# GpSimd multiplies the comparison of a partition's 34 keys by the triangle, at the head of its step

### Which function is being tuned?

```python
# 6250 nodes, 200000 edges sorted by dst, D = 128
def L0(x, edge_index, edge_attr, ...):          # one message layer
    row, col = edge_index
    ef = concatenate([x[row], x[col], edge_attr], axis=-1)
    h = relu(batchnorm(ef @ W1 + b1))
    msgs = h @ W2 + b2
    out = segment_sum(msgs, row) / (counts + 1)[:, None]
    return out + x
def L1(x, W0, b0, W1, b1, W2, b2, edge_index):  # three graph convolutions
    ...                                         # h = h @ W; sum of h[src] * norm by dst; + b; relu
x = layernorm(x + L0(x, ...))
x = layernorm(x + L1(x, ...))
```

### What was edited?

VectorE no longer multiplies the comparison by the triangle. It signals that the comparison is written; GpSimd waits for that signal as the first thing in its step, multiplies in place, and signals VectorE, which waits for it ahead of the first addition. VectorE's eight products now follow one another. One semaphore is new (`same_ready`), one that is used up by then carries the second signal (`xT_in`), and an unused one is dropped.

```diff
@@ pool_1, step @@
+                        if bkt:
+                            put(pool, S["same_ready"], s + 1)
+                            nc.gpsimd.tensor_tensor(sel[:, :, B:SEL, :], sel[:, :, B:SEL, :], earlier, ALU.mult).then_inc(S["xT_in"], 1)
                         if a_:
@@ dve_1, step @@
-                    LINKS = 11
+                    LINKS = 9
...
-                            same = mark(V.tensor_tensor(sel[:, :, B:SEL, :], key_2[:].unsqueeze(1).to_broadcast(dims), pairs.to_broadcast(dims), ALU.is_equal))
+                            V.tensor_tensor(sel[:, :, B:SEL, :], key_2[:].unsqueeze(1).to_broadcast(dims), pairs.to_broadcast(dims), ALU.is_equal).then_inc(S["same_ready"], 1)
                             dve.wait_ge(S["hot_ready"], s + 1)
                             if not (isinstance(s, int) and s == 0):
                                 dve.wait_ge(S["prod_used"], s)
-                            for f in range(4):
-                                product(f)
-                            after(same)
-                            counted = mark(V.tensor_tensor(sel[:, :, B:SEL, :], sel[:, :, B:SEL, :], earlier, ALU.mult))
-                            for f in range(4, 8):
+                            for f in range(8):
                                 last = product(f)
                             last.then_inc(S["prod_ready"], 1)
                             dve.wait_ge(S["based"], s + 1)
                             selected = mark(V.tensor_tensor(sel[:, :, 0:B, :], hot_p, base_2[:].unsqueeze(1).to_broadcast([P, TG, B, 2]), ALU.mult))
                             if st_:
                                 stat(0)
-                            after(counted)
+                            dve.wait_ge(S["xT_in"], s + 17)
                             after(selected)
                             first = mark(V.tensor_tensor(sel[:, :, 0:41, :], sel[:, :, 0:41, :], sel[:, :, 42:83, :], ALU.add))
```

More of the change, by code:

```diff
@@ L131, in general_path @@
         step = sem("step")
-        outputs = sem("outputs")
         LOADS = 0
@@ L553, in build @@
         one_col = sb("one_col", [P, 1]); zero_col = sb("zero_col", [P, 1]); pid1 = sb("pid1", [P, 1]); deg_all = sb("deg_all", [P, B]); in_degree = sb("in_degree", [P, B])
-        S = {n: sem(n) for n in """src_in attr_in const_in weights_in xT_in dv dve_start pe_start ints_done fields_done attr_hi rec_out proj_ready p_done q_done hi res mid low
+        S = {n: sem(n) for n in """src_in attr_in const_in weights_in xT_in dv dve_start pe_start same_ready ints_done fields_done attr_hi rec_out proj_ready p_done q_done hi res mid low
              hot_ready base_ready based orank_ready prod_ready prod_used cells_ready turned rows_ready hsd_ready hsd_used t_read
```

### Where does the old version spend its time?

How to read it: one execution, slowest core, us unless ns; L and a number is a source line. 1 busy time by engine, 2 the same in 40 slices (tenths; PEclk the granted TensorE clock), 3 DMA queues, 4 the chain that set the end, 5 groups by cost and what they waited for, 6 DMA issues and landing times.

```text
span 4243.2 us, 98090 instructions
## 1 busy us (share of the span) xinstructions
PE 3771.9 (89%) x39213; PEld 2618.3 (62%) x39213; DVE 2796.8 (66%) x4158; ACT 1247.6 (29%) x2294; POOL 538.2 (13%) x396
## 2 busy tenths in 40 slices
PE   3398888888889599999999999964699999999998
PEld 3266656666566488888888888853344444444444
DVE  5899999999999388887888888868411111111112
ACT  3133333333333255554555455531000000000000
POOL 0034545444444100000000000000000000000000
PEclk7699999999999799999999999985799999999999
DMA  5122222222223533333333334330466656656664
GB/s 188 56 82 78 84 89 78 82 78 90 83 79 105 126 132 124 130 125 121 131 124 131 114 131 131 125 114 0 139 194 197 198 190 198 199 167 226 207 207 138
DMA packets 411083, 550.87 MB, mean 130 GB/s; under 512 B 181958, under 2 KB 347562, under 8 KB 404074
## 3 DMA queue, kind: packets, MB, share of 16 engines
q1 hardware_dynamic: 404234, 540.96, 40.0%
q10 hardware_dynamic: 6624, 6.42, 0.4%
HBM read 437.76 MB, written 109.56 MB: 129 GB/s over the span
## 4 chain that ended last, share of the span: by engine, by line
PE 63%; DVE 25%; issue 8%; DMA 2%; SPq 1%; ACT 1%; DVEq 1%; POOL 0%; ACTq 0%; POOLq 0%
PE py L1525 27%; PE ph L1264 9%; PE ph L1266 9%; PE pSum L1280 9%; DVE prod_raw L1063 7%; DVE ring_raw L1034 7%; PE ph L1260 3%; PE pY L827 1%; DVE q L1118 1%; DVE q L1113 1%; DMA q_dram<-q3st 1%; PE pbk L867 1%; DMA deg_dram<-deg_all 1%; PE pg L1513 1%; DVE rank L1136 1%
## 5 line engine op out<-in xcount | busy, mean ns | idle before, releaser
L1525 PE MATMUL py<-ring_raw,p 128*128 128x512 bf16 (+1 forms) x3822 | 784.3, 367 | 11.2 <-DMA ring_raw<-at_dram 9.3
L1264 PE MATMUL ph<-p,prod_raw 128*128 (+1 forms) x7056 | 780.4, 219 | 5.1 <-issue 5.1
L1266 PE MATMUL ph<-q,prod_raw 128*128 128x128 bf16 x7056 | 780.7, 220 | 0.0
L1525 PEld LDWEIGHTS py<-ring_raw,p 128*128 128x128 bf16 x3822 | 362.3, 98 | 424.7 <-issue 12.3
L1314 ACT ACTIVATE x<-ph 128x512 bf16<-128x512 f32 x588 | 352.1, 599 | 674.7 <-PE ph L1266 674.7
L1386 DVE SCALAR_TENSOR_TENSOR ring_raw<-ph,x 128x512 f32<-128x512 f32 x588 | 404.9, 689 | 210.1 <-ACT x L1314 207.7
L1260 PE MATMUL ph<-wvb,x 128*128 128x128 bf16 x2352 | 515.4, 219 | 17.1 <-DVE prod_raw L1374 17.1
L1264 PEld LDWEIGHTS ph<-p,prod_raw 128*128 128x128 bf16 x7056 | 493.7, 98 | 44.7 <-issue 5.6
L827 PE MATMUL pY<-p,ring_raw 128*128 128x384 bf16 x2401 | 499.4, 330 | 1.9 <-POOL ring_raw L766 1.9
L1280 PE MATMUL pSum<-x,ring_raw 128*128 128x384 bf16 x2401 | 499.1, 327 | 0.3 <-DVE x L1391 0.3
L1266 PEld LDWEIGHTS ph<-q,prod_raw 128*128 128x128 bf16 x7056 | 495.2, 98 | 0.0
(11 more groups left out here) (262 smaller groups left out, 4545.2 us busy)
## 6 DMA issues: line engine op xcount, KB each, us to landing
ring_raw<-at_dram SPq DMA_DIRECT2D x252, 896.0 KB, 4.8
prod_raw<-lrow_dram SPq DMA_DIRECT2D x147, 768.0 KB, 4.2
at_dram<-ring_raw SPq DMA_DIRECT2D x49, 1568.0 KB, 5.6
prod_raw<-lrow_dram SPq DMA_DIRECT2D x49, 832.0 KB, 4.4
arow_dram<-x SPq DMA_DIRECT2D x147, 73.5 KB
x<-arow_dram SPq DMA_DIRECT2D x147, 54.0 KB
x<-pq_dram SPq DMA_DIRECT2D x49, 128.0 KB, 2.2
q<-q_dram SPq DMA_DIRECT2D x1, 4704.0 KB, 25.6
```

The source lines that it names most:

```text
L1264: nc.tensor.matmul(bank[:, k * P:(k + 1) * P], T[q][:, 0, at:at + P], p_b[:, :, m3, :].rearrange("p a d -> p (a d)"), start=False, stop=False)
L1266: last = nc.tensor.matmul(bank[:, k * P:(k + 1) * P], T[q][:, 1, at:at + P], q3[:, c, m3, :], start=False, stop=m3 == 2)
L1525: last = nc.tensor.matmul(py[par][:, 0:w], g3[c % 2][:, 7 * i + m, k, :], ring[i][:, 0:w // P, m, :], start=i == m == k == 0, stop=i == m ...
```

### How fast was the old version?

| what | value |
|---|---|
| time, median of 3 runs | 4249.36 us (4246.72 to 4250.31) |
| profiled execution, its own time | 4244.67 us |
| profiled execution, span | 4243.2 us |
| TensorE busy | 3771.9 us (89%) |
| VectorE busy | 2796.8 us (66%) |
| ScalarE busy | 1247.6 us (29%) |
| GpSimd busy | 538.2 us (13%) |
| mean granted TensorE clock | 0.943 of full speed |

### What was expected?

The prediction took VectorE to bound phase one. A hold-up of 2.2 us less 0.67 us saved gave 1.5 us a step, 75 us over 49 steps, and 4249 + 75 = 4324 us, between 4275 and 4362 us.

### What happened to the run time?

The kernel now needs 1.4% more time.

The changed kernel takes 4309.37 us (median of 4 runs, 4308.17 to 4311.06), the kernel before in the same comparison 4248.3 us: a ratio of 1.0144, with a 95% interval of 1.013 to 1.0158. It is slower by 61 us. The profiled execution spans 4309.2 us, 66.0 us more than before.

A forecast was written before the change was run, and what follows sets the result against it.

The forecast's parts named there:

- VectorE bounds phase one: Phase one: VectorE is busy 29.90 of 30 us, so time taken off or added to it counts in full, in 49 blocks.
- The removal: Phase one, VectorE: taking the multiply of 1156 numbers off it saves 0.67 us a step, 33 us in all.
- GpSimd has room: Phase one, GpSimd: busy 10.74 of 30 us; its result is wanted some 8 us later, so VectorE should not wait.
- The price goes with the length of GpSimd's instruction: Phase one, VectorE beside GpSimd's multiply: held up 0.24 us per 128 numbers, so 2.2 us a step for 1156.
- The other side: Phase one: GpSimd's price is 0.24 us per instruction whatever its length; 21 us gained, 4228 us; chance of faster 0.10.

### Why was the prediction right, and one term of it too large?

The diff takes a multiply of 1156 bf16 numbers off VectorE in each of 49 steps and gives it to GpSimd. The kernel became slower by 61 us (4309.37 against 4248.3 us); forecast were 4324 us, 75 us slower, in a range of 4275 to 4362 us. **The main cause: GpSimd's multiply stops VectorE for about 2 us, three times as long as VectorE took to do it itself (0.67 us), in a phase in which VectorE never rests.** With the multiply left out on both engines, and the handshake kept, the kernel took 4216.86 us. It was 33.0 us under the kernel before, which has VectorE's own multiply, and the changed kernel is 61.1 us over it. So GpSimd's multiply adds 94.0 us where VectorE's own added 33.0 us.

- *VectorE bounds phase one, so every us on it counts.* Right. It was busy for 29.90 of 30 us before and for 29.93 of 30 us after, and phase one ends 65.5 us later in the trace, the rest of the kernel taking as long as before to 0.5 us. One step of the 49 was free: there VectorE waited 5.79 us for TensorE while GpSimd multiplied.
- *The removal is worth 0.67 us a step, 33 us.* Right: without the multiply on either engine the kernel was 33.0 us faster than before. The pace from start to start was the right measure; the multiply's own length, 0.75 us, would have made it 37 us.
- *GpSimd has room, and VectorE won't stand at the wait.* Right. GpSimd's multiply ended near 801.8 us in a step in which VectorE came to the addition at 806.6 us. Even with the multiply done twice, the group of products grew by 2.02 us, the price of one more multiply, and nothing was lost at the wait.
- *The price goes with the length of GpSimd's instruction: 0.24 us for 128 numbers, so 2.2 us for 1156.* Right in kind, and the one term that was mis-sized. One of the eight products went from 1.01 to 3.03 us, a stop of 2.01 us; by the times of whole kernels, the free step among them, it was 94.0/49 = 1.92 us a step. For 578 numbers the stop was 1.03 us, which gives 1.70 ns a number between the two lengths. The 0.24 us had been a fourth of the 0.96 us by which four products grew beside four short GpSimd sums, carried over to nine times the length, and 0.24/128 is 1.88 ns a number: the rate of a short instruction, with whatever is fixed in it, was taken for that of a long one. How much of the excess is a fixed part isn't shown, as the short sums are of f32 and the multiply is of bf16. With 1.92 us in place of 2.2 the sum is 1.25 us a step, 61 us.
- *The other side: the price is fixed for each instruction, 4228 us.* Ruled out: with GpSimd multiplying 578 of the 1156 numbers, the multiply cost 47.1 us against 94.0 us for all of them.

What is behind the price was tested as far as these runs go. The same multiply on a tensor that VectorE doesn't touch at that time cost 87.7 us, so it isn't that both work in one tensor. The traces show one product stopped for nearly all the time that GpSimd works: with VectorE idle, GpSimd's multiply took 2.21 us for the full length, 1.23 us for the half and 2.11 us in the other tensor, and it stopped VectorE for 2.01, 1.03 and 1.92 us. That is its own length less 0.2 us each time, and the short sums fit, with 0.41 us alone against a stop of 0.24 us. GpSimd in turn is begun late: beside the products its multiply has 2.86 us in the record, of which the first 0.8 us or so pass until the running product ends. The engines take turns. The Trainium skill says this in "SBUF — State Buffer", section "SBUF: two separate sides": GpSimd and VectorE have one pair of memory ports between them; a VectorE instruction with two inputs in that memory and a GpSimd instruction that reads it exclude each other, and the one that starts first has the pair for its whole length. By that rule the stop lasts as long as GpSimd's instruction does, and the traces agree to 0.2 us, with 2.01 us of 2.21. The same skill, in "GPSIMD Engine Reference", section "Elementwise — side-by-side cycle accounting", has about 2.6 cycles for each number of a two-input operation, beside a measurement in f32, which at the page's 1.2 GHz is an estimate of 2.2 ns; measured here, in bf16, were 1.70 ns, and for this case the measurement decides.

Whether every VectorE instruction is stopped was not tried, but two places in the traces bear on it. In the kernel before, an addition of two inputs had 0.53 us beside a GpSimd instruction, where its median is 0.32 us. With the multiply done twice, a reduction, which has one input, kept its usual 0.53 us beside GpSimd instructions that took no more than their own 0.43 and 0.46 us. First the addition with GpSimd's instruction, then the reduction with GpSimd's two:

```profile
197.46 0.53 DVE L1131 TENSOR_TENSOR q<-q 128x340 bf16<-128x340 bf16 x1
197.37 0.43 POOL L766 TENSOR_TENSOR ring_raw<-ring_raw,identb 128x128 bf16<-128x128 bf16 x1 [196.96 <-ACT ring_raw L912]
```

```profile
457.83 0.53 DVE L1136 TENSOR_REDUCE rank<-q 128x34 bf16<-128x374 bf16 x1
457.82 0.43 POOL L770 TENSOR_TENSOR ring_raw<-ring_raw,identb 128x128 bf16 x1 [8.87 <-ACT ring_raw L916]
458.20 0.46 POOL L775 TENSOR_TENSOR x<-x 128x128 f32<-128x128 f32 x1
```

So not all VectorE work is stopped; that the number of inputs makes the difference is argued from these places and not shown by a run. Not tried either: whether a GpSimd instruction that reads less would cost less.

### What carries over to other kernels?

Idle time on GpSimd is not free to use while VectorE is the bound: work moved there stopped VectorE's products for nearly as long as GpSimd worked at it, here 1.70 ns for each number of two-input bf16 work, where VectorE needed 0.67 us for all 1156. Beside such VectorE work the move pays only if GpSimd is faster at it than VectorE, or if VectorE waits for something else meanwhile, as in the one free step. The price can be estimated before the move: compare the same group of VectorE instructions with and without a GpSimd instruction beside it, and stretch the difference with the length, knowing that the short sums overstated it here. Better still is the time that the GpSimd instruction takes with VectorE idle: less 0.2 us, that was the stop in every case of this kernel.

### What did the runs show that was not expected?

The stop isn't spread over the VectorE instructions that overlap GpSimd's; one instruction has all of it (1012, 1013 and 3027 ns shortest, median and longest of eight), while the profile counts it as busy. So a share of 99.8% busy hid 2 us in each step, and the row to look for is the longest of a group, not its median, which was 1015 ns before and after. Beside it, the comparison of 1156 numbers took 0.75 us in the first steps, with GpSimd idle, and 0.96 to 1.02 us in the steps shown, with short GpSimd sums under way: the kernel before paid the same price, in small pieces, in all of its steady steps.
